# First convolution as the short algorithm along rows, and turned rows and the resampling's row products in float32 on array quarters

### Which function is being tuned?

```python
# layer 0: attention over the 4096 points, out = w_last @ (softmax(theta^T phi) g) + x
# layer 1
feat = conv2d(x, conv_w, padding=3, dilation=3)      # 3x3, 128 -> 64 channels
feat = gelu(batchnorm(feat))
F2 = fft2(feat)                                      # spectral attention and gating of F2 follow,
y = concatenate([out_f, gate], axis=1)               # magnitudes of two inverse transforms
x = y + x
# layer 2
x = conv(x, w, padding=2) + b_conv + bias            # 3x3, 128 -> 128, 66 x 66 points
x = _sep_pass(x, up_filter, axis=2, up=2, pad=(9, 8), gain=2)   # 12 taps, rows
x = _sep_pass(x, up_filter, axis=3, up=2, pad=(9, 8), gain=2)   # 12 taps, columns
x = where(x >= 0, x, 0.2 * x) * sqrt(2)
x = _sep_pass(x, down_filter, axis=2, down=2)
x = _sep_pass(x, down_filter, axis=3, down=2)
# layer 3: linear attention over the points and two 128x128 products with gelu
```

### What was edited?

`conv1` computes output rows y and y + 3 together from four combinations of input rows (V - W and the like, tile VW, made by GpSimd and VectorE) and four combinations of the weights (w1, and w1u made once by GpSimd): strips of 3 + 3 rows, 11 of them in 6 groups, 12 products to a strip instead of 9 to 8 rows. ScalarE halves two of the four results, GpSimd adds and subtracts them, VectorE adds the rest, and Gelu reads that from SBUF. `turn` writes a row's two halves to two row and column quarters of the array, in float32, and ScalarE and VectorE each evict one half of the rows into XT. `up_rows` takes XT in float32 on the four quarters. The banks of the up and down products and of the edges are dealt out anew, and GpSimd's clearing of U comes after its last sums. In the diff lines of context and declarations of semaphores are left out.

```diff
@@ -32,6 +32,10 @@
...
+WR = 2 * DIL
+NW = -(-H // WR)
+NP = -(-NW // 2)
+WB = DIL * W
@@ -62,6 +66,10 @@
...
+def conv1_rows(m):
+    return min((WR * (2 * m + 1) + 8) // 8 + 1, NB)
...
 def inside(at, n, tap, pad):
@@ -94,7 +102,8 @@
...
-        X = sb("X", [C, N])
+        XX = sb("XX", [C, (DIL + H + WR) * W])
+        X = XX[:, DIL * W:DIL * W + N]
@@ -102,6 +111,7 @@
...
+        w1t, w1u = sb("w1t", [C, 3, CB]), sb("w1u", [C, 2, 3, CB])
@@ -165,9 +175,13 @@
...
-        XhS, at = place("XhS", 0, [128, C, H], f32r)
-        XeS, at = place("XeS", at, [128, 2, EK, C], f32r)
+        VW, at = place("VW", ARENA - NW * 4 * WB * 4, [C, NW, 4, WB])
+        t12, at = place("t12", w3_end, [128, 2, 2 * WB])
+        sd12, at = place("sd12", at, [128, 2, 2 * WB])
+        y1, at = place("y1", at, [128, 2, 2 * WB])
...
+        XT, at = place("XT", 0, [128, CB, H])
+        XeS, at = place("XeS", 2 * at, [128, 2, EK, C], f32r)
@@ -194,9 +208,10 @@
...
-        banks = [ctx.enter_context(nc.psum_tensor(f"banks{i}", [128, n * BW], f32)) for i, n in ((0, 1), (1, 1), (2, 1), (3, 2), (5, 1), (6, 2))]
-        bank = [t[:, h * BW:(h + 1) * BW] for t, n in zip(banks, (1, 1, 1, 2, 1, 2)) for h in range(n)]
-        psA, psB = banks[3], banks[5]
+        banks = [ctx.enter_context(nc.psum_tensor(f"banks{i}", [128, n * BW], f32)) for i, n in ((0, 2), (2, 1), (3, 2), (5, 1), (6, 2))]
+        bank = [t[:, h * BW:(h + 1) * BW] for t, n in zip(banks, (2, 1, 2, 1, 2)) for h in range(n)]
+        psA, psB = banks[2], banks[4]
+        psR = (banks[0], banks[2])
@@ -238,6 +255,15 @@
         def columns(j):
...
+        def image_rows(m, by):
+            at = (WR * 2 * m + DIL + by) * W
+            if 2 * m + 1 < NW:
+                return XX[:, at:at + 2 * WR * W].rearrange("p (i q) -> p i q", i=2)[:, :, 0:WB]
+            return XX[:, at:at + WB]
...
+        def vw(m, j):
+            return VW[:, 2 * m:2 * m + 2, j, :] if 2 * m + 1 < NW else VW[:, 2 * m, j, :]
@@ -468,28 +494,37 @@
...
             def conv1():
-                for m in range(NB // 2):
+                pe.wait_ge(w1u_done, 1)
+                for m in range(NP):
...
-                    pe.wait_ge(x1_done, min(2 * m + 3, NB))
-                    if m >= 2:
-                        pe.wait_ge(f_done, 2 * m - 2)
-                    for n, t in enumerate((4, 0, 1, 2, 3, 5, 6, 7, 8)):
-                        ky, kx = divmod(t, 3)
-                        for h in range(2):
-                            r = 2 * m + h
-                            to = bank[m % 2][h * CB:(h + 1) * CB, :].rearrange("p (y x) -> p y x", x=W)
-                            y, x = inside(8 * r, 8, DIL * ky, DIL), inside(0, W, DIL * kx, DIL)
-                            last = pe.matmul(to[:, y, x], w1[:, t, :], Xi[:, shifted(y, 8 * r + DIL * (ky - 1)), shifted(x, DIL * (kx - 1))],
-                                             start=n == 0, stop=n == TAPS - 1)
+                    if m < 3:
+                        pe.wait_ge(vw_early, 4 * m + 4)
+                    else:
+                        pe.wait_ge(vw_sums, 2 * m - 4)
+                        pe.wait_ge(vw_diffs, 2 * m - 4)
+                    for j in (1, 2, 0, 3):
+                        if m >= 2 and j in (1, 0):
+                            pe.wait_ge((c1y_done, c1t_done)[j], m - 1)
+                        for n, kx in enumerate((1, 0, 2)):
+                            u = w1u[:, j - 1, kx, :] if j in (1, 2) else w1[:, 2 * j + kx, :]
+                            x = inside(0, W, DIL * kx, DIL)
+                            for h in range(min(2, NW - 2 * m)):
+                                to = bank[(1, 0, 0, 1)[j] + 3 * (m % 2)][h * CB:(h + 1) * CB, j // 2 * WB:(j // 2 + 1) * WB].rearrange("p (y x) -> p y x", x=W)
+                                of = VW[:, 2 * m + h, j, :].rearrange("p (y x) -> p y x", x=W)
+                                last = pe.matmul(to[:, :, x], u, of[:, :, shifted(x, DIL * (kx - 1))], start=n == 0, stop=n == 2)
+                        if j == 2:
+                            last.then_inc(c1m_ready, 1)
...
             def spectra():
                 for q in range(NT):
-                    pe.wait_ge(f_done, (min(2 * TG * (q + 1), H) - 1) // 8 + 1)
+                    pe.wait_ge(f_done, (min(2 * TG * (q + 1), H) - 1) // WR + 1)
+                    if q == 1:
+                        pe.wait_ge(c1t_done, NP)
@@ -627,10 +662,10 @@
             def turn(e, half):
...
-                if e >= 1:
-                    pe.wait_ge(xt_dve, 2 * (e - 1) + half + 1)
+                pe.wait_ge((xt_act, xt_dve)[half], e)
                 for s in range(n):
-                    last = pe.transpose(bank[2 + half][0:W, s * C:(s + 1) * C], Xc[:, at + s, 0:W], ident[:, :])
+                    for p in (slice(0, CB), slice(CB, C)):
+                        last = pe.matmul(bank[2 + half][p, s * CB:(s + 1) * CB], Xc[p, at + s, 0:W], ident[p, p], start=True, stop=True)
...
             def edge(e, s):
@@ -638,11 +673,12 @@
...
-                to = bank[6 + n % 2]
-                if n >= 2:
-                    kind, count = divmod(s - 2, 3) if s >= 2 else (2, s + 1)
-                    before = e if s >= 2 else e - 1
-                    pe.wait_ge((edge_low, edge_y, edge_r)[kind], 3 * before + count + 1)
+                to = bank[6 + n % 2] if e == 0 else bank[7]
+                if e == 1:
+                    pe.wait_ge((edge_r, edge_low, edge_y, edge_r)[(s + 2) // 3], 3 + (s - 1) % 3 + 1 if s else 3)
+                elif n >= 2:
+                    kind, count = divmod(s - 2, 3)
+                    pe.wait_ge((edge_low, edge_y, edge_r)[kind], count + 1)
@@ -662,12 +698,14 @@
                 def up_rows(G, s):
...
-                        pe.wait_ge(xt_dve, 2 * NR2)
+                        pe.wait_ge(xt_act, NR2)
+                        pe.wait_ge(xt_dve, NR2)
...
-                    for k in range(PC):
-                        ps, pair = bank[s][:, k * UM:(k + 1) * UM], XhS[:, GC * G + 2 * k:GC * G + 2 * k + 2, :]
-                        pe.matmul(ps, pair, upH[:, :], start=True, stop=False)
-                        last = pe.matmul(ps, pair, upL[:, :], start=False, stop=True)
+                    for k in range(2):
+                        for a in range(2):
+                            for r in range(2):
+                                w, h = slice(r * W, (r + 1) * W), slice(a * H, (a + 1) * H)
+                                last = pe.matmul(psR[s][h, r * BW + k * UM:r * BW + (k + 1) * UM], XT[w, PC * G + 2 * k + a, :], upm[w, :], start=True, stop=True)
...
                 def up_columns(G, s):
@@ -676,18 +714,20 @@
...
-                            last = pe.matmul(bank[2 + a][0:UM, 0:PC * UM], up[half, :], part[half, s, :], start=n == 0, stop=n == 2)
+                            last = pe.matmul(bank[(2, 5)[a]][0:UM, 0:PC * UM], up[half, :], part[half, s, :], start=n == 0, stop=n == 2)
...
                 def down_columns(G, s):
-                    pe.wait_ge(z_done, max(G - 1, 0))
+                    pe.wait_ge(z_done, G)
+                    if G == 0:
+                        pe.wait_ge(edge_r, 3)
...
                         for k in range(PC):
-                            c = 2 * k + a
+                            c = PC * (k // 2) + 2 * (k % 2) + a
                             for x in (slice(0, CB), slice(CB, UM)):
-                                last = pe.matmul(bank[4 + s][x, c * H:(c + 1) * H], Yt[0:UM, s, a, shifted(x, k * UM)], dnw[:, :], start=True, stop=True)
+                                last = pe.matmul(bank[6][x, c * H:(c + 1) * H], Yt[0:UM, s, a, shifted(x, k * UM)], dnw[:, :], start=True, stop=True)
@@ -915,19 +955,31 @@
...
             def layer1():
-                def feature(r):
-                    act.wait_ge(c1_ready, r // 2 + 1)
-                    half = slice(r % 2 * CB, (r % 2 + 1) * CB)
-                    act.activation(Fc[0:CB, columns(r)], bank[r // 2 % 2][half, :], ACT.Gelu, bias=bn1b[half, :], scale=bn1s[half, :]).then_inc(f_done, 1)
+                def halved(m):
+                    act.wait_ge(c1m_ready, m + 1)
+                    act.wait_ge(c1s_done, max(2 * m - 2, 0))
+                    p = slice(0, 128 if 2 * m + 1 < NW else CB)
+                    act.activation(t12[p, m % 2, :], bank[3 * (m % 2)][p, 0:2 * WB], ACT.Copy, scale=0.5).then_inc(c1t_done, 1)
...
+                def feature(i):
+                    act.wait_ge(c1y_done, i // 2 + 1)
+                    half, n = slice(i % 2 * CB, (i % 2 + 1) * CB), min(WR, H - WR * i) * W
+                    act.activation(Fc[0:CB, WR * W * i:WR * W * i + n], y1[half, i // 2 % 2, 0:n], ACT.Gelu, bias=bn1b[half, :], scale=bn1s[half, :]).then_inc(f_done, 1)
...
                 def transposed(q):
...
+                halved(0)
...
-                for r in range(NB):
-                    feature(r)
+                for m in range(NP):
+                    if m >= 1:
+                        halved(m)
```

(118 more changed lines are left out.)

### What does the profiler show before the change?

How to read it: one execution, slowest core, us unless ns; L and a number is a source line. 1 busy time by engine, 2 the same in 40 slices (tenths; PEclk the granted TensorE clock), 3 DMA queues, 4 the chain that set the end, 5 groups by cost and what they waited for, 6 DMA issues and landing times.

```text
span 619.8 us, 11813 instructions; the slowest of 8 cores (614.8 to 619.8 us)
## 1 busy us (share of the span) xinstructions
PE 588.6 (95%) x4711; PEld 371.7 (60%) x4711; DVE 393.8 (64%) x619; ACT 314.8 (51%) x597; POOL 255.1 (41%) x206
## 2 busy tenths in 40 slices
PE   7979999999999999999999988977999999999897
PEld 3345555555555555555454356654999988886752
DVE  3967777777777777777342562468366358676743
ACT  4544554645646555564653335576345455644324
POOL 2456686676776767687785450007000000000000
PEclk9989999999999999999999996998999999999998
DMA  8200000000000000000000000000000000000003
GB/s 221 49 1 2 1 1 1 2 1 0 2 2 2 1 0 2 2 1 0 2 1 1 1 1 2 2 2 1 1 0 2 1 1 2 3 3 1 1 1 135
DMA packets 6429, 7.00 MB, mean 11 GB/s; under 512 B 2662, under 2 KB 4072, under 8 KB 6376
## 3 DMA queue, kind: packets, MB, share of 16 engines
q1 hardware_dynamic: 6088, 6.26, 3.5%
q10 hardware_dynamic: 288, 0.00, 0.0%
HBM read 4.17 MB, written 2.10 MB: 10 GB/s over the span
## 4 chain that ended last, share of the span: by engine, by line
PE 87%; ACT 5%; DVE 4%; issue 2%; DMA 1%; SPq 0%; ACTq 0%
PE banks L438 19%; PE banks L405 15%; PE banks L611 9%; PE banks L385 6%; PE banks L485 5%; PE banks L410 5%; PE banks L690 3%; PE banks L679 2%; PE banks L419 1%; PE banks L310 1%; PE banks L508 1%; PE banks L304 1%; PE banks L732 1%; PE banks L669 1%; DVE mx L1120 1%
## 5 line engine op out<-in xcount | busy, mean ns | idle before, releaser
L1511 POOL TENSOR_TENSOR evens<-evens,E 128x512 f32<-128x512 f32 x144 | 184.2, 1279 | 62.5 <-ACT E L902 49.8
L1120 DVE TENSOR_REDUCE mx<-banks 128x1 f32<-128x1024 f32 x128 | 155.8, 1223 | 53.3 <-PE banks L386 53.1
L902 ACT ACTIVATE E<-banks 128x512 f32<-128x512 f32 x256 | 132.4, 602 | 106.3 <-PE banks L410 105.4
L438 PE MATMUL banks<-E,g 128*64 128x512 f32 x512 | 124.3, 607 | 0.0
L438 PEld LDWEIGHTS banks<-E,g 128*64 128x64 f32 x512 | 31.3, 137 | 60.0 <-issue 53.6
L1153 DVE TENSOR_TENSOR banks<-E,banks 128x512 f32<-128x512 f32 x80 | 54.9, 686 | 13.0 <-ACT E L902 12.9
L385 PE MATMUL banks<-PhH,ThH 64*128 64x512 f32 x128 | 58.0, 454 | 3.2 <-DVE mx L1120 2.5
L386 PE MATMUL banks<-PhH,ThH 64*128 64x512 f32 x128 | 58.4, 456 | 0.0
L405 PE MATMUL banks<-ThH,PhH 64*128 64x512 f32 x256 | 52.1, 400 | 0.0
L410 PE MATMUL banks<-MR,minus_sb 64*128 64x512 f32 x256 | 51.2, 394 | 0.0
L405 PE MATMUL banks<-ThL,PhH 64*128 64x512 f32 x256 | 51.2, 394 | 0.0
(11 more groups left out here) (246 smaller groups left out, 986.3 us busy)
## 6 DMA issues: line engine op xcount, KB each, us to landing
X_sb<-x SPq DMA_DIRECT2D x8, 256.0 KB, 7.0
out<-oo SPq DMA_DIRECT2D x8, 256.0 KB, 2.0
w<-w SPq DMA_DIRECT2D x1, 576.0 KB, 7.4
w_sb<-w SPq DMA_DIRECT2D x1, 288.0 KB, 6.2
wkvc_sb<-wkv SPq DMA_DIRECT2D x1, 128.0 KB
wlast_sb<-wlast SPq DMA_DIRECT2D x1, 65.0 KB
wth_sb<-wth SPq DMA_DIRECT2D x1, 64.0 KB, 2.0
ident_sb<-ident SPq DMA_DIRECT2D x1, 64.0 KB, 6.7
```

The lines of the kernel that those rows point to most:

```text
L438: last = pe.matmul(psYH[h * CB:(h + 1) * CB, :], g32[:, i + h, :], E32[:, (T + h) % NE, :], start=i == 0, stop=i == MC - 2)
L902: act.activation(E32[:, T % NE, :], psS[T % NS], ACT.Exp).then_inc(exp_done, 1)
L1120: v.reduce_max(mx4[:, j % 2, t, m:m + 1], of[:, :], AX.X).then_inc(a_used, 1)
L1511: pool.tensor_tensor(evens[:, :], evens[:, :], E32[:, T % NE, :], ALU.add).then_inc(pool_sum, 1)
```

### What were the times without the change?

| | |
|---|---|
| median of 3 runs | 619.81 us (619.53 to 620.11) |
| the profiled execution | 621.69 us, span of the slowest core 619.8 us |
| spans of the 8 cores | 614.8 to 619.8 us |
| busy in the span | PE 588.6 us (95%), PEld 371.7, DVE 393.8 (64%), ACT 314.8 (51%), POOL 255.1 (41%) |
| chain that ended last | PE 87%, ACT 5%, DVE 4%, issue 2% |
| first convolution, 333 to 366 us | PE busy 33.00 of 33.00 us, DVE 15.00, ACT 9.93, POOL 16.50 |
| resampling, 503 to 528 us | PE busy 24.51 of 25.00 us, DVE 19.79, ACT 15.07 |

### What was predicted before the run?

The prediction took TensorE to bound both the first convolution and the resampling. From 619.8 us it took 5 for the convolution and 3.5 for resampling with turned rows, giving 611.3 us, range 605 to 618.

### Did it help?

New time over old: 1.0109, so slower.

| | before | after |
|---|---|---|
| median | 619.96 us (619.53 to 630.71, 4 runs) | 626.91 us (626.45 to 627.48, 4 runs) |
| ratio of after to before | | 1.0109, 95% interval 1.0097 to 1.0122 |
| span of the slowest core, profiled | 619.8 us (core 2) | 625.7 us (core 1) |
| busy PE | 588.6 us | 586.8 us |

The account below looks back on a forecast made before the run.

Parts of the forecast that it names:

- Turned rows: Turned rows between conv2's products: four small instructions, 0.13 us, instead of one of about 0.11; 64 rows, 1.5 us worse.
- First convolution: First convolution with the short algorithm: 7.3 us less on TensorE, 2 us back behind the last group, net gain 5.
- The term for TensorE: TensorE's products in the first convolution: six groups of 3.8 us, 23 us instead of 30.3, so 7.3 us less.
- The term for the tail: Evictions behind the first convolution's last group, with U's clearing falling on the last copy of Fc: 2 us added.
- my statement that only the last group's evictions show: First convolution: halving, sums, addition and Gelu show only behind the last group; 2 us put on the tail.
- the clearing of U, which I had named: End of first convolution: GpSimd's clearing of U, 3.52 us for one part, falls on VectorE's last copy of Fc.
- Resampling: Row products in the resampling: 5.7 us saved over 16 groups, 1.5 returned by single-bank waits.
- The mechanism: Resampling: sixteen small instructions on array quarters take 0.53 us a group, where eight row products took 0.89.
- 1.5 us for waits: Resampling: single-bank waits of the down product and of the edges return 1.5 us of the saving.
- The sum itself: Whole kernel: 619.8 - 5 - 3.5 = 611.3 us, with 3.5 from a net gain of 2.7 to 4.
- The other side: First convolution: in-order GpSimd serves products, sums and clearing, so sums come late; 622 us, chance of slower 0.09.
- the terms of that way: First convolution, GpSimd's sums late: TensorE waits 2 us in each of five groups, the tail 3.5 us more.

### Why was the prediction wrong?

**Main cause.** The change is slower because TensorE takes longer over the turned rows. Each row was one transposition over all 128 channels and is four float32 instructions on two quarters of the array. Twenty of the 22 turns stand between products of conv2 and the edge that use the whole array, where TensorE has next to no idle time (0.7 us in the whole stretch, before and after), and each costs 0.35 us more than before: 0.71 to 1.06 us for three rows, 0.47 to 0.82 us for one row, from conv2's last product ahead of the turn to its second behind it. conv2's stretch grew from 68.8 to 75.8 us. With the old transposition put back on TensorE and everything else as changed, the kernel took 619.65 us instead of 626.91, and conv2's stretch 68.4 us. With the turned rows, the row products and the banks changed and the first convolution left as it was, it took 625.42 us.

**Turned rows: forecast 1.5 us worse, measured 7.0.** This is the step that failed most. I had priced a row at 0.13 us for four small instructions against 0.11 for a transposition. These prices held: a further row in a turn costs 0.12 us in both kernels. What I had put at nothing, without a reason, is the way from whole-array products to products on a part of the array and back, some twenty times, in a stretch that had run without such a change. It cost 0.35 us a turn, the same for four instructions and for twelve. A part of it is seen ahead of the turn (0.28 us instead of 0.19), where the loads of its weights start with its products and not under conv2's last product; the rest lies behind that: in the turn of one row conv2's next product starts 0.26 us behind the turn's first instruction instead of 0.03. The Trainium skill, "TensorEngine Tiling (Array Packing)", Key Properties, has it that changing the tiling mode, and not only the tile, drains TensorE. The trace agrees: the cost is one of each turn, whatever its number of instructions, and with column halves in place of quarters the kernel took 626.60 us and the step ahead of the turn 0.27 us. The same page, Restrictions, says that column tiling rules out the transpose mode for float32; no run here shows that.

**First convolution: forecast a net gain of 5 us, measured a loss of 1.6.** The term for TensorE was right: the convolution's products and the two small ones among them ended 6.0 us sooner (25.9 instead of 31.9 us; forecast 7.3). The term for the tail was 2 us and is about 7.6. Two things that were tested in runs fill most of it. First, ScalarE's order: the halving of group m + 1 stood behind the Gelus of group m, these behind VectorE's addition, that behind GpSimd's sums, and these behind the halving. The late halvings come every 3.7 to 3.9 us (353.8, 357.7, 361.4), the pace of TensorE itself, so a lag once there was never made up. From the second group on they began 4.0, 3.2, 5.5, 5.2 and 5.0 us after TensorE had gone on to the products behind theirs. The first lag is ScalarE's, which halved group 1 only behind group 0's Gelus at 344.1 us; the rise to 5.5 us came about while GpSimd stood at combinations of input rows for a later group (347.0 to 349.6 us, behind VectorE's addition to the image) ahead of the sums for this one. That second origin is read from the trace and was not run apart. With the halvings put first and the clearing of U delayed the kernel took 621.44 us, with the delay alone 624.57, as changed 626.91: 3.1 and 2.3 us. The wrong step was my statement that only the last group's evictions show: TensorE did wait only 0.2 us for the ring within the convolution, but the lag of all groups showed behind the last one. A ring through four in-order engines has a period, and I had not summed it. Second, the clearing of U, which I had named, held VectorE's last copy of Fc at 2.47 instead of 0.29 us. Another 1.3 us is the clock: over the last 72 instructions of the transforms' first step, after 6.8 us of waits, the granted clock was 0.50 (the lower level, 1.2 GHz), and they took 4.34 us; before, it was 0.80 over them on average and they took 3.06.

**Resampling: forecast 4.2 us gained, measured 1.5.** The mechanism held and was larger than forecast: the row products took 0.59 instead of 1.04 us a group, 0.45 rather than 0.36 saved, since the old ones, whole-array products between products on halves of the array, had cost 1.04 us there and not the 0.89 that I had added up. Over 16 groups that would be 7.2 us. I had returned 1.5 us for waits; 5.7 came back. TensorE's waits in the stretch grew from 0.7 to 3.9 us: 1.7 for VectorE's copies of Z, which the single bank of the down products now makes TensorE await, 1.5 in edge steps, 0.7 at the start. The remaining 2.5 us I read from the traces only: between edge steps of the same whole-array kind the old row products took 0.84 us (529.07 to 529.91), the new ones still 0.75 (534.27 to 535.02), so that the way into the quarters and back shows there too (0.75 us beside 0.59 in the groups without edge steps). The waits for Z were not run apart, so the bank as their cause is argued, not shown. The sum itself had taken 3.5 us for the resampling and the turned rows, where its own terms give 5.7 - 1.5 - 1.5 = 2.7.

**The other side.** I gave slower 9 in 100, with GpSimd's late sums as its cause and 622 us as its time. The time of the first convolution changed alone, 621.57 us, is near it by luck: TensorE waited 0.2 us for the groups' evictions and not 2 us in each of five, and the terms of that way (10 and 3.5 us on top of 611.3) add up to 624.8 and not 622. Its tail did come, longer than I had put it. The larger loss was in an item that I had entered with 1.5 us and not priced at its borders.

### What carries over to other kernels?

A group of instructions that sits between back-to-back products of TensorE is priced by the distance between its neighbours' starts, from the last product ahead to the second behind, and never by its duration or by a rate from a long row of the same kind alone. The rate gives the price of one more instruction; a group that takes the array from whole to part and back pays besides, here 0.35 us each time, for one row as for three. So look for the places where such groups are few and large, or leave them whole. When work moves from TensorE into a chain of evictions on other engines, write down each in-order queue and sum the ring: if its period equals TensorE's, any lag stays to the end, and taking work off TensorE buys nothing. The better kernel here would keep the old transposition and the new row products (619.65 us with the first convolution as changed) and put the halvings first and the clearing of U behind the last copy, which took 5.5 us off the changed kernel; the two together were not run.

### What did the runs show of the hardware?

- A 64x256 float32 copy on VectorE, SBUF to SBUF, took 2.47 us and ended when a GpSimd clearing ended, and 0.29 us with the clearing moved; in the same stretches VectorE's addition from a bank (0.56 us) was not held. The Trainium skill, "Trainium Architecture — The Big Picture", What this means for kernel authors, calls the port pair that the two engines share an exclusive lock and not a split of bandwidth; the ends of the two instructions agree.
- Small float32 products between whole-array products cost 0.35 us a visit more than transpositions of the same rows, with four instructions and with twelve; each further row cost 0.12 us in either form.
- Twelve instructions on quarters with 64 channels and twelve on column halves with 128 channels, 64 columns each, took 0.49 and 0.50 us to conv2's next product.
- The step from a whole-array product to products on a part took 0.28 us instead of 0.19; a whole-array float32 product behind float32r ones had no such step (0.11 us, as among themselves).
